# The first 512 tokens of the RWKV stage are computed inside the last 32 LSTM steps

### What does this kernel compute?

```python
# B: 512 steps one after the other, each needs the step before
f, o, g = split(x_t @ Wk + h @ Wr, 3)
c = c * sigmoid(f) + (1 - sigmoid(f)) * tanh(g)
h = sigmoid(o) * tanh(c)
...
# RWKV over B's hidden states, computed in log space with a running maximum
xk = x * mix_k + last_x * (1 - mix_k)        # the same for xv and xr
k, v, r = xk @ Wk.T, xv @ Wv.T, xr @ Wr.T
wkv = weighted running average of v, weights exp(k), decay exp(-exp(time_decay))
x = x + (wkv * sigmoid(r)) @ Wo.T
# modulated product, then a tree of 8 x 255 nodes
ys = cond / sqrt(256)
d = rsqrt((ys * ys) @ (weight * weight) + 1e-8)
y = (x * ys) @ weight * d
logits = y @ W_in.T + b_in                   # a path of 8 nodes is followed in each of 8 trees
x = x + (silu(logits) * on_path) @ W_out.T
```

### Which lines change?

Tile 0 of RWKV, up to the divisor, is cut into pieces, one or two for a step of B's last slot. VectorE issues a step's piece after the split of h and before the step's first sum; TensorE issues one 512-column fp32 matmul after the step's products; GpSimd and ScalarE place theirs beside the step's own work. At step 17 come 16 scans in one piece. The tree matrix is built on GpSimd in steps 3 to 6. The RWKV vectors and the modulation weight are loaded at the start, into space of their own, and the factors are made in the second and third sequence of the Mamba stage. After the last experts, A's inputs for a slot that does not exist are no longer computed. The diff, cut:

```diff
+SMIX, SPRJ, SEXP, SREC = 3, 5, 17, 23
...
+        vecs, oms, negws = sb("vecs", [P, 5, KD]), sb("oms", [P, 3, KD]), sb("negws", [P, KD])
+        mods = sb("mods", [P, 4, KD, B])
...
+        wcs, wc2 = (hBall[:, :, B + KD * 3 * D + z * D:B + KD * 3 * D + (z + 1) * D] for z in range(2))
...
+        four0 = (4, 3)
...
+            for a, n in enumerate(("td", "tf", "mk", "mv", "mr")):
+                sp.dma_start(vec[:, a], d[n]).then_inc(d_v, 16)
+            sp.dma_start(wcs, kp_(d["wc"])).then_inc(d_v, 16)
...
-            sp.dma_start(wk, kp_(d["rWkT"])).then_inc(d_p2, 16)
-            sp.dma_start(wv, kp_(d["rWvT"])).then_inc(d_p2, 16)
-            sp.dma_start(wrr, kp_(d["rWrT"])).then_inc(d_p2, 16)
+            sp.dma_start(wk, kp_(d["rWkT"])).then_inc(d_k, 16)
+            sp.dma_start(wv, kp_(d["rWvT"])).then_inc(d_k, 16)
+            sp.dma_start(wrr, kp_(d["rWrT"])).then_inc(d_k, 16)
             sp.dma_start(wor, kp_(d["rWoT"])).then_inc(d_p2, 16)
-            for a, n in enumerate(("td", "tf", "mk", "mv", "mr")):
-                sp.dma_start(vec[:, a], d[n]).then_inc(d_p2, 16)
...
+            for s in range(SL):
+                keep_b(NSLOT - 1, s)
+                if s < 3:
+                    olds(0, s)
+                if s == 3:
+                    nc.gpsimd.memset(one1, 1.0).then_inc(f_anc, 1)
+                    nc.gpsimd.memset(anc, 0.0).then_inc(f_anc, 1)
+                    levels(1, 4)
+                if s == 4:
+                    levels(4, 6)
+                if s == 5:
+                    levels(6, DEPTH + 1)
+                if s == 6:
+                    pool.wait_ge(f_anc, 2 * DEPTH + 2)
+                    pool.sem_inc(go, 1)
+                    nc.gpsimd.tensor_copy(anb, anc).then_inc(f_anc, 1)
+                    nc.gpsimd.tensor_scalar(anp, anc, 0.0, None, ALU.max).then_inc(f_anc, 1)
+                if s == SEXP + 1:
+                    carried(0)
+            pool.wait_ge(B_ring, T + 1)
+            pool.sem_inc(go, 1)
             for a in range(3):
-                olds(0, a)
-
-
-            for r in range(NT):
+                olds(1, a)
+            for r in range(1, NT):
...
+                if it == 2:
+                    pe.wait_ge(r_w2, KD + 1)
+                    for m in range(KD):
+                        for k in range(KD):
+                            last = mm_(ps[:, 6, m * B:(m + 1) * B], wc2[:, k, m * P:(m + 1) * P], ys2[:, k],
+                                       start=k == 0, stop=k == KD - 1)
+                    last.then_inc(r_m1, 1)
...
+                if it == 2:
+                    pe.wait_ge(r_m2, 1)
...
-                inputs_a(c + 1, 0)
+                if c + 1 < NSLOT:
+                    inputs_a(c + 1, 0)
                 down(c, ITEMS - 1)
-                inputs_a(c + 1, 1)
+                if c + 1 < NSLOT:
+                    inputs_a(c + 1, 1)
                 inputs_b(c)
...
+            def project_first(a, m, k):
+
+                if k == 0:
+                    pe.wait_ge(r_xf, KD * (a + 1))
+                    wait(pe, r_kv, KD * a)
+                last = mm_(ps[:, four0[m]], (wk, wv, wrr)[a][:, k, m * P:(m + 1) * P], xf[KD * a + k], start=k == 0,
+                           stop=k == KD - 1)
+                if k == KD - 1:
+                    last.then_inc(r_kvr, 1)
...
-            pe.wait_ge(f_anc, 2 * DEPTH + 4)
-            for h in range(2):
-                last = mm_(ps[0:HALF[h], 0, h:h + 1], anp[0:INNER, h * P:h * P + HALF[h]], one1[0:INNER], start=True, stop=True)
-            last.then_inc(f_thr, 1)
-            for a in range(3):
-                project(0, a)
+            for s in range(SL):
+                step(NSLOT - 1, s, wB3, COLS_B, topB, YB, B_x, (B_h, B_rest, B_lo), B_pre)
+                if s == SPRJ:
+                    pe.wait_ge(d_k, 16 * 3)
+                    pe.wait_ge(A_sm, 2 * T)
+                if SPRJ <= s < SPRJ + 12:
+                    q = s - SPRJ
+                    project_first(q // 4, q // 2 % 2, q % 2)
+                if s == SPRJ + 12:
+                    pe.wait_ge(f_anc, 2 * DEPTH + 4)
+                    for h in range(2):
+                        last = mm_(ps[0:HALF[h], 0, h:h + 1], anp[0:INNER, h * P:h * P + HALF[h]], one1[0:INNER],
+                                   start=True, stop=True)
+                    last.then_inc(f_thr, 1)
+            pe.wait_ge(d_p2, 16 * 7)
+            pe.wait_ge(B_sm, 3 * T)
             mixed(0)
             modulated(0)
...
+            act.wait_ge(d_v, 16 * 6)
+            fn(negw, vec[:, 0], ACT.Exp).then_inc(r_set, 1)
+            fn(wc2, wcs, ACT.Square).then_inc(r_w2, KD)
...
+                if it == 2:
+                    act.wait_ge(r_m2, 1)
+                    fn(dm1, dmod, ACT.Sqrt).then_inc(r_ys, 1)
...
+            def take(r, a, ms=range(KD)):
+
+                for m in ms:
+                    src = ps[:, four0[m] if r == 0 else 4 + m]
...
+            for s in range(SL):
+                for a in range(2):
+                    for m in range(KD):
+                        if s == SPRJ + 4 * a + 2 * m + 2:
+                            take(0, a, (m,))
+                if s == SEXP:
+                    act.wait_ge(r_set, 2)
+                    decays(0)
+                    shares(0)
+                    take(0, 2)
+                b_step(SL * (NSLOT - 1) + s + 1)
...
+                if it == 2:
+                    dve.wait_ge(r_set, 1)
+                    ts(negw, negw, -1.0, None, ALU.mult).then_inc(r_set, 1)
+                    ts(om, vec[:, 2:5], -1.0, 1.0, ALU.mult, ALU.add).then_inc(r_om, 1)
+                    ts(ys, cT[:], D ** -0.5, None, ALU.mult).then_inc(r_y, 1)
+                    dve.wait_ge(r_y, 1)
+                    tt(ys2, ys, ys, ALU.mult).then_inc(r_w2, 1)
+                if it == 3:
+                    dve.wait_ge(r_ys, 1)
+                    nc.vector.reciprocal(dmod, dm1).then_inc(r_y, 1)
...
+                if it == 2:
+                    dve.wait_ge(r_m1, 1)
+                    ts(dmod, ps[:, 6, 0:KD * B].rearrange("p (k b) -> p k b", k=KD), 1e-8, None, ALU.add).then_inc(r_m2, 1)
...
-                a_gates_in(c + 1)
-                a_cands_in(c + 1)
-                a_bring(c + 1, 0)
-
-            def slot(i, a=True, b=True):
+                if c + 1 < NSLOT:
+                    a_gates_in(c + 1)
+                    a_cands_in(c + 1)
+                    a_bring(c + 1, 0)
...
+                    if extra is not None:
+                        extra(s)
                     if b:
                         b_sum(m, s, 0)
...
-            def mix(r, a):
+            def mix(r, a, ks=range(KD)):
+                for k in ks:
                     dve.wait_ge(r_tmp, 3 * KD * r + KD * a + k + 1)
...
-            def peaks(r):
                 wait(dve, r_pre, 3 * r)
-                for k in range(KD):
+                for k in ks:
-                    for b in range(B):
+                    for b in bs:
...
-            for a in range(3):
-                mix(0, a)
-            peaks(0)
-            relative(0)
-            parts(0)
-            values(0)
-            sums(0, kp, bS)
-            sums(0, ev, sS)
-            numer(0)
-            joined(0)
-            for k in range(KD):
-                inverse(0, k)
+            def first_tile(s):
+
+                if s == 0:
+                    nc.vector.memset(pS[:, :, 0:B], FAR).then_inc(r_set, 1)
+                    nc.vector.memset(bS[:, :, 0:B], 0.0).then_inc(r_set, 1)
+                    nc.vector.memset(sS[:, :, 0:B], 0.0).then_inc(r_set, 1)
+                    dve.wait_ge(r_set, 5)
+                    dve.wait_ge(r_y, 2)
+                if SMIX <= s < SMIX + 6:
+                    mix(0, (s - SMIX) // KD, ((s - SMIX) % KD,))
+                for m in range(KD):
+                    for g in range(2):
+                        if s == SPRJ + 2 * m + 3 + g:
+                            peaks(0, (m,), (2 * g, 2 * g + 1))
+                if s == SPRJ + 7:
+                    lowered(0)
+                if s == SPRJ + 8:
+                    falls(0)
+                if s == SPRJ + 9:
+                    tops(0)
+                if s == SPRJ + 10:
+                    parts_k(0)
+                if s == SPRJ + 11:
+                    parts_q(0)
+                if s == SEXP:
+                    values(0)
+                    sums(0, kp, bS)
+                    sums(0, ev, sS)
+                if s == SEXP + 1:
+                    numer(0)
+                if s == SEXP + 3:
+                    joined_n(0)
+                if s == SEXP + 4:
+                    joined_d(0)
+                if s == SEXP + 5:
+                    joined_e(0)
+                if SREC <= s < SREC + 8:
+                    if s == SREC:
+                        dve.wait_ge(r_num, 4)
+                    q = s - SREC
+                    part = k1[:, q // 4, q % 4 * P:(q % 4 + 1) * P]
```

(87 more changed lines are left out.)

### What does the profiler show before the change?

One profiled execution on the slowest core, in us unless ns is written; L12 is line 12 of the kernel. 1 busy time (PEld: TensorE's weight loads), 2 busy tenths in 40 slices (PEclk: granted clock), 3 DMA queues, 4 the chain that ended last, 5 costly groups with the idle time before them and its releaser, 6 DMA issues.

```text
span 3012.0 us, 117230 instructions
## 1 busy us (share of the span) xinstructions
PE 2812.0 (93%) x48172; PEld 2487.4 (83%) x48172; DVE 1855.4 (62%) x10192; ACT 1111.3 (37%) x5351; POOL 370.4 (12%) x1215
## 2 busy tenths in 40 slices
PE   6998599999999999999999999999999999539999
PEld 4555599999999999999999999999999999514444
DVE  5777547565665657474838474656656574566763
ACT  3333225243433435252615252434334352323331
POOL 3000001011111111110101010111111111042200
PEclk8889595868677776859595958686777768569999
DMA  2000600000000000000000000000000000200000
GB/s 100 1 1 26 207 2 4 2 4 3 3 3 3 3 3 4 2 4 2 5 2 5 2 4 2 4 3 3 3 3 3 3 4 2 75 0 1 7 8 14
DMA packets 26067, 39.93 MB, mean 13 GB/s; under 512 B 8129, under 2 KB 18617, under 8 KB 25273
## 3 DMA queue, kind: packets, MB, share of 16 engines
q1 hardware_dynamic: 25529, 32.42, 3.2%
HBM read 30.32 MB, written 2.10 MB: 11 GB/s over the span
## 4 chain that ended last, share of the span: by engine, by line
PE 81%; DVE 11%; ACT 3%; issue 3%; POOL 1%; DMA 0%; DVEq 0%; SPq 0%; POOLq 0%; ACTq 0%
PE ps L681 30%; PE ps L742 22%; PE ps L754 10%; PE ps L840 4%; PE ps L857 3%; PE ps L808 3%; PE ps L651 2%; PE ps L529 1%; DVE smB L1262 1%; DVE XsA L1262 1%; DVE hfA L1303 1%; PE ps L715 1%; ACT sB L981 1%; PE ps L634 1%; DVE hfB L1364 1%
## 5 line engine op out<-in xcount | busy, mean ns | idle before, releaser
L681 PE MATMUL ps<-hfA,wA 128*128 128x4 bf16 (+2 forms) x18432 | 603.2, 170 | 48.0 <-DVE hfA L1303 35.2
L681 PEld LDWEIGHTS ps<-hfA,wA 128*128 128x128 bf16 x18432 | 555.2, 104 | 89.4 <-DVE hfA L1303 33.7
L681 PE MATMUL ps<-hfB,wB 128*128 128x4 bf16 (+2 forms) x18432 | 582.2, 170 | 36.9 <-DVE hfB L1364 34.4
L681 PEld LDWEIGHTS ps<-hfB,wB 128*128 128x128 bf16 x18432 | 538.3, 104 | 48.9 <-DVE hfB L1364 28.6
L1424 DVE TENSOR_TENSOR sgM<-sgM,ps 128x256 f32<-128x256 f32 x352 | 148.4, 422 | 594.3 <-ACT sgM L989 594.1
L742 PE MATMUL ps<-hA,arena 128*128 128x128 f32 x3392 | 473.8, 291 | 0.0
L742 PEld LDWEIGHTS ps<-hA,arena 128*128 128x128 f32 x3392 | 443.8, 207 | 0.0
L989 ACT ACTIVATE sgM<-ps 128x256 f32<-128x256 f32 x352 | 134.8, 383 | 799.9 <-PE ps L742 799.9
L754 PE MATMUL ps<-hE,arena 128*128 128x128 f32 x2816 | 372.0, 275 | 0.0
L754 PEld LDWEIGHTS ps<-hE,arena 128*128 128x128 f32 x2816 | 342.8, 192 | 0.0
L742 PE MATMUL ps<-hW,arena 128*128 128x128 f32 x2240 | 299.9, 275 | 0.0
(11 more groups left out here) (252 smaller groups left out, 3545.8 us busy)
## 6 DMA issues: line engine op xcount, KB each, us to landing
arena<-in_rg SPq DMA_DIRECT2D x7, 640.0 KB, 7.4
arena<-in_ru SPq DMA_DIRECT2D x7, 640.0 KB, 7.9
arena<-in_rd SPq DMA_DIRECT2D x7, 640.0 KB, 8.1
arena<-in_xT SPq DMA_DIRECT2D x2, 1024.0 KB, 6.8
outT<-arena SPq DMA_DIRECT2D x8, 256.0 KB, 2.4
arena<-in_fWinT SPq DMA_DIRECT2D x1, 2040.0 KB
arena<-in_WinT SPq DMA_DIRECT2D x1, 1160.0 KB, 9.5
arena<-in_fWoutT SPq DMA_DIRECT2D x1, 1024.0 KB
```

Source lines behind the costliest of these rows:

```text
L681: last = mm_(y[:, m - lo, q, 0:parts], w3[:, part, k, cols[m] * P:(cols[m] + 1) * P], h3[:, 0:parts, k], start=part == 2 and m == lo and k ...
```

### How fast was the old version?

| | before |
|---|---|
| median of 3 runs | 3013.51 us (3012.63 to 3013.8) |
| profiled execution, its span | 3013.72 us, 3012.0 us |
| busy over the span | PE 93%, DVE 62%, ACT 37%, POOL 12% |
| 2600 to 2620 us (B alone) | PE 10.10, DVE 11.35, ACT 6.67, POOL 1.71 us; PE clock 0.50 |
| 2641 to 2660 us | PE 3.03, DVE 7.89, ACT 4.08, POOL 14.39 us; PE clock 0.50 |
| 2660 to 2680 us | PE 12.55, DVE 13.58, ACT 10.09, POOL 0.00 us; PE clock 0.84 |
| 2680 to 2714 us | PE 11.19, DVE 22.98, ACT 0.36, POOL 16.11 us; PE clock 0.59 |
| 2714 to 2760 us (tree) | PE 45.70, DVE 27.33, ACT 21.37, POOL 0.00 us; PE clock 1.00 |

### What was predicted before the run?

B's last 32 steps were taken as bound by latency, not by any engine. About 56 us off the end, 30 us longer steps and 3 - 1.5 + 1.5 = +3 elsewhere net -23: 2990 us, range 2979 to 3001.

### What happened to the run time?

New time over old: 0.989, so faster.

| | before | after |
|---|---|---|
| median | 3013.07 us of 4 runs (3011.48 to 3013.8) | 2982.78 us of 4 runs (2975.09 to 3649.91) |
| profiled execution's span | 3012.0 us | 2981.6 us |

The ratio is 0.989, 95% interval 0.9872 to 0.9908: about 30 us less. One of the four runs after lasted 3649.91 us at a mean granted clock of 0.599 (the others 0.774 to 0.776); the ratio leaves it out, and without it the median is 2982.24 us.

What follows compares the result with a forecast made beforehand.

Steps and rivals of the forecast that it cites:

- the ring: B's last 32 steps, latency-bound: 2.17 us a step, VectorE idle 0.39; only a piece's excess over that delays it.
- The eight reciprocals: Quarter reciprocals on VectorE in B's last 32 steps, 0.83 us each: 4 us longer.
- numerator and three joins: Tile 0's pieces on VectorE in B's last 32 steps: 3.5 us longer.
- the five elementwise pieces: Tile 0's pieces on VectorE in B's last 32 steps, 1.2 to 1.5 us each: 4.5 us longer.
- Mixes, peak scans and elementwise pieces, steps 3 to 16: VectorE in B's last 32 steps: six mixes 3 us, four pairs of scans 2, five elementwise pieces 4.5 longer.
- 1.5 more for TensorE: Extra matmul in B's steps: about 1.7 us at clock 0.50 against 1.04 idle, mostly hidden by VectorE's delay: 1.5 us.
- The block of 16 scans in step 17: Values and scans at 464 ns, 8.5 us, after about 1.5 us waiting for ScalarE's table load and exponential: 9.5 us.
- GpSimd, forecast 2 us because long scalings hold up the copy of h: B's steps 0 to 2: two 1.6 us scalings in each exceed a step and delay that copy: 2 us.
- The Mamba stage: Before B's steps: ScalarE waits for loads issued last and each engine gets small extra work: +3 us.
- A's inputs past the end: A's inputs left out after the last experts: -1.5 us.
- The ratio and what follows: Behind B: a slow clock and GpSimd's later scalings around the ratio: +1.5 us.
- the case that the prediction made against itself: Pieces cost nearly twice: TensorE at half clock exceeds the ring in 12 steps, GpSimd slows VectorE, Mamba stage delayed; 3016 us.

Runs made afterwards that it cites:

- light projections: Changed kernel with tile 0's 12 projections on the upper 16 bits of each operand, in one pass: steps 12 to 16 take 14.20 us, whole time 2973.99 us.

### Why was the prediction right, and which steps of it missed?

**The main cause.** The first instruction of the path that still stands behind B's last step is the ratio. It started 58.58 us after the last step's matmuls did and now starts 2.49 us after them; in return the 32 steps grew from 67.90 to 93.66 us. 56.1 - 25.8 = 30.3 us, the whole gain. The prediction had 56 and 30. That this comes from the overlap is shown by undoing it: with tile 0 and the tree behind B again and the rest of the change kept, the kernel took 3006.76 us, with the tree alone put back into the steps 2998.97, with both 2982.78. The tile's overlap is worth about 16 us, the tree's 8 to 11, the side parts 3 to 7.

**Why the trade pays.** Behind B the work stood in a row in which one engine waited for another. The chain that ended last, before:

```profile
2643.74 5.06 POOL wAx L460 x3
...
2674.72 0.95 ACT arena L1058
```

From GpSimd's first scaling to the exponential, 31.0 us went by behind B; the same work (scalings, tree matrix, mixes, projections, first scans, elementwise pieces) lengthens steps 0 to 16 by 10.4 us. From the exponential to the ratio it was 23.7 us (2674.72 to 2698.37), and in steps 17 to 30 it costs 15.4.

**What hides in a step.** The forecast took the ring's 0.39 us of idle VectorE as free and charged the rest of every piece. That was the right mechanism and a little dear. A numerator and the first quarter reciprocal, each between the split of h and the step's first sum, after:

```profile
2628.79 0.17 DVE L1419 TENSOR_TENSOR hfB<-hfB 128x8 f32<-128x8 f32 x1
2628.87 1.22 DVE L1646 TENSOR_TENSOR arena<-arena 128x1024 f32<-128x1024 f32 x1
2630.01 0.28 DVE L1309 TENSOR_REDUCE smB<-ps 128x8 f32<-128x32 f32 x2
...
2645.03 0.94 DVE L1752 RECIPROCAL arena<-arena 128x128 f32<-128x128 f32 x1
2645.89 0.22 DVE L1309 TENSOR_REDUCE smB<-ps 128x8 f32<-128x32 f32 x2
```

From the start of the piece to the start of the sum are 1.14 and 0.86 us, and the steps grew by 2.82 - 2.17 = 0.65 and, as the mean of the eight, by 2.49 - 2.18 = 0.31: 0.49 and 0.55 us hide. The 0.49 are the 0.39 of idle time and 0.09 by which the piece starts before the split in front of it has ended (2628.87, and the split lasts to 2628.96). The eight reciprocals cost 2.5 us (forecast 4), numerator and three joins 2.2 (3.5), the five elementwise pieces 3.3 where TensorE does not hold the steps too (14.20 - 10.88; forecast 4.5).

**Mixes, peak scans and elementwise pieces, steps 3 to 16, forecast 9.5 us on VectorE, with 1.5 more for TensorE.** The stretch of steps 5 to 16 grew by 8.0 us, steps 3 and 4 by 1.6, 9.6 in all for a forecast of 11; and 1.1 of the 9.6 is GpSimd's doing, as said below, and 0.6 belongs to the next step: step 17's matmuls start late, at 2618.44 for an h that was ready at 2617.84, since TensorE is still at step 16's projection. That leaves 7.9. The picture of TensorE as mostly hidden behind VectorE was half of the truth. TensorE was at half clock and had no idle time at all in these steps: 1.00 for the ring's matmuls and 1.85 for the projection, 2.85 us in each. VectorE's pieces held steps 12 to 16 nearly as long. With projections of 0.59 us the five steps took 14.20 us, with short pieces on VectorE 14.27, with both 10.88, against 14.27 in the changed kernel and 10.88 before. A saving on one engine alone would have bought almost nothing there. TensorE's own price, what the light projections gain by the start of step 18, is 1.6 us.

**The block of 16 scans in step 17, forecast 9.5 us.** The step grew by 8.0, and by 8.6 where its matmuls did not start late (10.74 - 2.16, with light projections). VectorE waits 1.73 us for the table load and the exponential on ScalarE, then works 1.23 us on the values and 6.12 on the scans, and 0.5 of the 9.1 hide. The mis-sized term is the scans: they had been priced at 16 times their mean of 464 ns, 7.4 us, while the row of the trace that gives this mean also gives 6.1 us busy for all 16. Their durations overlap, and the mean times the count is too much.

**GpSimd, forecast 2 us because long scalings hold up the copy of h.** This step failed. No step waited for the copy. Small operations of VectorE were stretched while GpSimd worked: five of 0.17 us to 0.41 to 0.64 beside the scalings in steps 1 to 4, and two to 1.11 and 1.94 us beside the two large products in step 19. Beside a scaling they ended 0.7 us after its start, and one that began 0.9 us into a scaling (2574.41) took its usual 0.17; beside a product they ended only with it. Steps 0 to 2 paid 0.8 us for it. Steps 3 and 4 grew by 1.6 us with a mix in each; a step with a mix and no scaling beside it grew by 0.23 (2.39 for 2.16, with light projections), so about 1.1 of the 1.6 is GpSimd's, an estimate. That makes 1.9 for a forecast of 2, and the agreement is luck, since the reason was another. Step 19, which the sum did not hold at all, paid 2.7. With GpSimd's products cut to 8 columns of 512 the step took 2.25 us and not 4.95. The Trainium skill has this in its page SBUF — State Buffer, section Who interferes with whom: a VectorE instruction with two inputs in SBUF contends with a GpSimd instruction that reads SBUF. The trace agrees: the two reduces at 2632.17, which read PSUM while the first product ran, took their usual 0.30 us together.

**The Mamba stage, forecast +3 us.** This step failed. ScalarE did wait 8.65 us for the late loads, but before the change it had stood idle there too, for 10.04 us; it finished its new work and a table load 0.8 us before it was next needed. The small operations in the second sequence added nothing (64.5 us from the first sequence's result to the second's, 64.4 before). In eight traces A's first step started at 298.1 us (before) and at 300.9, 297.8, 300.7, 296.4, 295.4, 299.2 and 298.5 (kernels that share the new Mamba stage, 298.4 on average). These differ as much among themselves as from before. Of the changed kernel's 2.8 us, 0.6 were there at the first sequence's result and 2.1 came in the fourth sequence, in which the change has no work: it took 64.5 us for 62.4, and 62.4 again in three of the other kernels with the new stage. From the end of the first experts (436.2 us for 433.0) to that of the last but one (2425.9 for 2425.4), in code that is the same in both, 2.7 us were won back. One trace alone, the changed kernel's 300.9, would have seemed to confirm the 3 us. A cost below about 2 us cannot be told from this scatter.

**A's inputs past the end, forecast -1.5 us.** From the end of the last experts but one to the end of the last, 141.6 us became 140.8, and from there to B's first matmul 4.9 became 4.4: 1.3 us, near the forecast.

**The ratio and what follows, forecast +1.5.** Measured 314.4 against 313.6 us, +0.8.

**The total, -23 forecast and -30 measured.** It erred on the dear side by many small terms:

| term | forecast | measured |
|---|---|---|
| off the end | -56 | -56.1 |
| VectorE's and TensorE's pieces, steps 3 to 16 | 11 | 7.9 |
| scan block, step 17 | 9.5 | 8.6 |
| numerator and joins | 3.5 | 2.2 |
| eight reciprocals | 4 | 2.5 |
| GpSimd, steps 0 to 4 | 2 | 1.9 |
| step 19 | none | 2.7 |
| Mamba stage and A's inputs, all up to step 0 | +1.5 | -0.9 |
| ratio and what follows | +1.5 | +0.8 |

The 32 steps came out 4.2 us cheaper although step 19 was missing. Of the case that the prediction made against itself, 3016 us, two parts came true and the third was not seen: TensorE did stay at half clock and exceed the ring in 12 steps, and GpSimd did slow VectorE, but they cost 1.6 and 4.6 us; the Mamba stage was not held up by an amount that the traces show. The -0.9 up to step 0 is of one pair of traces, and of the size of their scatter.

### What carries over to other kernels?

Work may be threaded into a chain that is bound by latency, and is charged only for what exceeds the idle time at its slot; count that per step and for every engine, since two engines can bound a step at the same height and then a saving on one alone gives nothing. Keep large GpSimd operations out of such a ring even where the schedule has no dependence on them: two products cost one step 2.7 us here. Price a block of like instructions by its busy time and not by its mean. Before a term of 3 us is read from two traces of 3000, see how far traces of unchanged code lie apart.

### What did the runs show of the hardware?

TensorE's granted clock stayed at half through a stretch without idle time. Windows of the changed kernel (busy us and counts, granted clock, DMA share, GB/s):

```profile
2584.00:2601.00 17.00, 16.79 (x228) 9.52 (x229) 12.96 (x65) 5.62 (x32) 6.34 (x21) 0.50 0.08 25
2601.00:2618.00 17.00, 17.00 (x229) 9.52 (x228) 13.79 (x61) 6.07 (x33) 0.98 (x6) 0.50 0.08 25
2667.00:2684.00 17.00, 11.64 (x17) 4.67 (x18) 7.66 (x13) 0.81 (x1) 10.34 (x7) 0.69 0.00 0
```

The columns are TensorE's matmuls and weight loads, VectorE, ScalarE and GpSimd. In the first two windows TensorE was busy for 33.79 of 34 us, alternating 36 matmuls of 4 to 12 columns with one fp32 product of 512 columns, at 1.2 GHz. Behind B, with 11.64 us busy of 17, in products of 512 columns, the clock was 0.69 on average, and 1.00 from 2684 us on. The Trainium skill says in TensorE: Matmul & The Clock Gate, Part 1, that the default is throttled and that activity releases the throttle. Behind B the trace agrees; inside B's steps 33.79 busy us of 34 left the clock at 0.50, and why is not shown by any run here.

The time of the Mamba stage also differed from run to run in one and the same code. The window from 150 to 200 us, first after, then with the light projection:

```profile
150.00:200.00 50.00, 45.27 (x193) 26.98 (x192) 38.10 (x81) 17.86 (x32) 0.00 (x0) 0.92 0.00 0
```

```profile
150.00:200.00 50.00, 45.28 (x211) 27.84 (x211) 39.28 (x82) 18.20 (x32) 0.00 (x0) 0.97 0.00 0
```

A's first step started at 300.9 us in the first and at 296.4 in the second, 4.5 us that no edit made. Of these, 2.4 were there at the first sequence's result (100.5 and 98.1 us), and 2.1 came in the third sequence, which took 64.4 and 62.3 us. In all eight traces the third and the fourth sequence took either 64.4 to 64.5 or 62.3 to 62.4 us, and nothing between. From 250 to 290 us the granted clock was 0.91 in the four traces whose fourth sequence took 62.4 us, and 0.83 in the other four.
